# Reciprocal roots of a decoder layer's norms: GpSimd's power operation in place of VectorE's twelve-step chains

## The chip, the core and the metric

One core of one Trainium2 chip runs the whole layer in one launch. The metric is the device time of that launch in microseconds (us); lower is better. Engines are named as the profile names them: PE is TensorE (PEld its weight loads), DVE VectorE, ACT ScalarE, POOL GpSimd, SP SyncE. Each engine runs its own instructions strictly in program order and waits on semaphores.

## What is computed

A post-norm decoder layer over 4 sequences of 1024 tokens, 256 wide:

```python
x1 = layernorm(x + self_attention(x * rsqrt(mean(x*x) + 1.19e-7) * g))   # 16 heads, segments of 128 rows, 16 memory rows
x2 = layernorm(x1 + cross_attention(x1, context))                        # 16 heads, 77 keys
y  = layernorm(x2 + moe(x2) + sigmoid(gate(x2)) * shared_expert(x2))     # top 2 of 8 experts, inner width 352
# layernorm(v) = (v - mean(v)) / sqrt(var(v) + 1e-5), no gain or bias
```

Each of the three layer norms and the root mean square at the head of the self attention needs 1/sqrt of one number per token. Tokens lie on the 128 partitions; a tile of 512 tokens is 4 blocks, so the roots of one tile are an array of 128x4.

## The kernel before

**Tiling.** 4096 tokens are 32 segments of 128 (the self attention's unit) and 8 tiles of 512 (the unit of norms and cross attention). The launch has two programs after one another: `self_attention` (profile 0 to about 1125 us) and `experts` (the rest).

**Order.** The order of work is written out by hand as lists of steps. All engines walk the same list (`ATTENTION`, then `EXPERTS`), and each emits its part of a step. `ORDER` gives the steps of a segment: `g` scales the rope table, `p` projects (PE L1102; DVE L1227 to L1230 rotate, POOL L1043 adds), `r` transposes, `s` makes scores (PE L1124, DVE L1234 takes their maximum as `score_bias`, ACT L1354 exponentiates), `n` normalises (DVE L1241, POOL L1052 and L1054), `t`, `m`, `a`, `y` finish the segment. `LAYER` gives the cross attention of the tile before and both of its norms; `mixed` spreads these steps over the segment steps, one after each dot. In the experts part, `combine_steps` gathers expert outputs with POOL's indirect DMAs (L1531), adds them on DVE (L1686), and norms and stores a tile: `fs` (sums), `fr` (root), `fn` (scaling, ACT L366, output DMA). The shared expert of the last four tiles runs between those steps: `up` (PE L1558), `hi` (DVE L1645), `down` (PE L1568).

**The root steps.** 32 of them: 8 for the root mean square (`sr`, one per tile, split in three parts put between steps of the segment), 8 for each of the two norms of the layer (`n1r`, `n2r`, three parts each), 8 final ones (`fr`, in one piece). All run on DVE by `rsqrt_steps`: a bit trick for the first guess (L326 to L328) and three Newton rounds of three instructions (L331 to L333), then `shift` for a norm (L359) or a scale (L1197): 13 instructions on 128x4 arrays, each waiting for the one before it. `norm_sums` (L350) makes mean and variance ahead of it; `norm_scale` (ACT, L366, four instructions of 128x256) applies the result and waits for `shift`. `load(T + 1)` of the next x tile waits on SP for the scaling of an earlier tile, since they share a buffer.

## Time and profile before

| | |
|---|---|
| median of 3 runs | 1657.33 us (1655.93 to 1659.48) |
| the profiled execution, its own time | 1659.04 us |
| its span (first to last instruction) | 1656.8 us |
| mean granted PE clock | 0.946 of full speed |
| PE busy | 1417.0 us, 86% |
| DVE busy | 916.3 us, 55% |
| ACT busy | 835.6 us, 50% |
| POOL busy | 612.3 us, 37% |

Spans of PE end by a model, so a busy PE isn't PE at its peak. In the rows of a timeline, the two numbers ahead are start and length in us, and the bracket holds how long the engine was idle before the row and who ended that.

### The profile page before, as it was taken

The numbers are of one execution on the slowest core, as the hardware profiler recorded it, in microseconds if no ns is written. First come the engines' busy times: TensorE is split into PE (matmuls) and PEld (weight loads), VectorE is DVE, ScalarE is ACT, GpSimd is POOL, SyncE is SP. The second block draws the span as 40 slices with busy tenths as digits, with TensorE's granted clock in tenths as the row PEclk, the third lists the DMA queues.
The fourth block names the chain that finished last, engine by engine and source line by source line (L and its number), as shares of the span: only waits on it lengthen the run. The fifth ranks groups of instructions, "written<-read, shape, count | busy, mean of one in ns | idle before, by whom it ended". The sixth has DMA issues, their size and how long they took to land. (4 is left out here: it accounts for less than half of the span.)

```text
span 1656.8 us, 30152 instructions
## 1 busy us (share of the span) xinstructions
PE 1417.0 (86%) x10360; PEld 1006.9 (61%) x10360; DVE 916.3 (55%) x2391; ACT 835.6 (50%) x2367; POOL 612.3 (37%) x631
## 2 busy tenths in 40 slices
PE   3889988799998879979897899898778899999975
PEld 1556566567656656756565576566346577767643
DVE  5554564664656466466646565653343544566465
ACT  4546555555655555555445556455234444444422
POOL 1444443344444334433434444342342051221070
PEclk9999999899999989999999899898889999999988
DMA  6080101000110100011001001000841353344241
GB/s 193 2 275 20 38 20 49 33 21 19 64 38 20 50 32 21 20 64 39 13 26 63 19 21 47 19 11 27 304 178 48 105 198 100 115 145 137 90 137 42
DMA packets 101537, 118.60 MB, mean 72 GB/s; under 512 B 17943, under 2 KB 90180, under 8 KB 101393
## 3 DMA queue, kind: packets, MB, share of 16 engines
q1 hardware_dynamic: 81376, 75.80, 14.2%
q10 hardware_dynamic: 13872, 24.09, 4.4%
q0 software_dynamic: 6144, 16.79, 3.1%
q8 instruction: 91, 1.49, 0.4%
q14 instruction: 54, 0.43, 0.1%
HBM read 64.61 MB, written 52.04 MB: 70 GB/s over the span
## 5 line engine op out<-in xcount | busy, mean ns | idle before, releaser
L1354 ACT ACTIVATE probs<-ps_s,score_bias 128x144 f32<-128x144 f32 x512 | 187.6, 378 | 232.2 <-DVE score_bias L1234 232.1
L1102 PE MATMUL ps_work<-w_qkv_split,x_transposed_split 128*128 128x512 f16 x1152 | 287.3, 390 | 14.8 <-DVE x_transposed_split L1215 8.7
L1043 POOL TENSOR_TENSOR roped<-rot_cos,rot_sin 128x512 f32<-128x512 f32 x128 | 163.7, 1280 | 235.0 <-DVE rot_sin L1230 234.9
L1102 PEld LDWEIGHTS ps_work<-w_qkv_split,x_transposed_split 128*128 128x128 f16 x1152 | 112.3, 101 | 132.5 <-issue 34.5
L1052 POOL TENSOR_TENSOR probs<-probs,sum_reciprocal 128x512 f32<-128x512 f32 x128 | 137.7, 1076 | 138.1 <-DVE sum_reciprocal L1241 138.1
L1227 DVE TENSOR_TENSOR rot_cos<-ps_work,rope_scaled 128x512 f32<-128x512 f32 x128 | 87.7, 685 | 85.9 <-PE ps_work L1102 85.3
L1531 POOL DMA_INDIRECT x_scores<-values_by_expert,pair_place x64 | 61.9, 968 | 178.4 <-DMA values_by_expert<-pairs_out 127.3
L1234 DVE TENSOR_REDUCE score_bias<-ps_s 128x4 f32<-128x576 f32 x128 | 96.3, 752 | 54.5 <-PE ps_s L1124 53.3
L542 POOL TENSOR_TENSOR x_scores<-x_scores,x_max 128x1232 f32<-128x1232 f32 x32 | 72.3, 2260 | 144.1 <-DVE x_max L729 144.1
L1631 DVE SCALAR_TENSOR_TENSOR silu_gate<-ps_m,silu_gate 128x352 f32<-128x352 f32 (+2 forms) x102 | 57.2, 561 | 120.6 <-PE ps_m L1595 65.0
L1720 ACT ACTIVATE silu_gate<-ps_m 128x352 f32<-128x352 f32 (+2 forms) x102 | 50.3, 493 | 108.6 <-PE ps_m L1558 68.8
L1354 ACT ACTIVATION_READ_ACCUMULATOR probs<-ps_s,score_bias 128x1 f32 x512 | 103.9, 203 | 0.0
L1246 DVE SCALAR_TENSOR_TENSOR ads_out_transposed_split<-ps_work,ads_out_transposed_split 128x512 f16<-128x512 f32 x64 | 43.8, 690 | 108.1 <-ACT ads_out_transposed_split L1370 107.8
L1124 PE MATMUL ps_s<-k_transposed,q_transposed 64*128 64x144 f32 x1024 | 100.2, 315 | 0.0
L1365 ACT COPY probs_transposed<-ps_work 128x512 f32<-128x512 f32 x128 | 76.4, 597 | 42.1 <-PE ps_work L1130 39.4
L1614 PE MATMUL ps_m<-w_down_split,x_then_y 128*128 (+1 forms) x702 | 90.6, 274 | 7.7 <-DVE pairs_transposed_split L1664 6.4
L1162 PE MATMUL ps_work<-w_out_split,ads_out_transposed_split 128*128 128x256 f16 x768 | 94.2, 273 | 2.5 <-ACT x_probs_transposed L867 1.9
L1058 POOL TENSOR_TENSOR expert_weights_split<-expert_weights,expert_weights_split 128x768 f16<-128x768 f32 x27 | 44.4, 1645 | 138.2 <-ACT expert_weights L1330 138.2
L1595 PE MATMUL ps_m<-w_gate_split,pairs_transposed_split 128*128 x468 | 83.6, 315 | 9.2 <-ACT pairs_out L1759 7.5
L1124 PEld LDWEIGHTS ps_s<-k_transposed,q_transposed 64*128 64x128 f32 x1024 | 72.1, 191 | 31.3 <-issue 31.3
L1162 PEld LDWEIGHTS ps_work<-w_out_split,ads_out_transposed_split 128*128 128x128 f16 x768 | 74.5, 98 | 24.1 <-issue 3.9
L1144 PE MATMUL ps_work<-mem_probs_transposed,mem_v_blocks 64*128 64x128 f32 x512 | 46.1, 330 | 49.9 <-ACT mem_probs_transposed L1361 47.2
(230 smaller groups left out, 3131.4 us busy)
## 6 DMA issues: line engine op xcount, KB each, us to landing
expert_split<-expert_weights_split ACTq DMA_DIRECT2D x27, 384.0 KB, 2.6
tokens_by_expert<-zero_rows SPq DMA_DIRECT2D x2, 4992.0 KB, 25.2
x_then_y<-tokens_by_expert SPq DMA_DIRECT2D x78, 128.0 KB
values_by_expert<-pairs_out SPq DMA_DIRECT2D x78, 128.0 KB
x_then_y<-in_x SPq DMA_DIRECT2D x8, 512.0 KB, 4.4
x_rows<-x_heads_then_x SPq DMA_DIRECT2D x8, 512.0 KB, 4.9
x_split_rows<-x_transposed_split SPq DMA_DIRECT2D x8, 512.0 KB, 2.7
x_split_loaded<-x_split_rows SPq DMA_DIRECT2D x8, 512.0 KB, 6.4
```

What stands on the lines that cost most here:

```text
L542: pool.tensor_tensor(x, x, bcast(c.mx[:, t % 2, :].rearrange("p (g h) -> p g h", g=KD), 3, NCTX), ALU.subtract).then_inc(c.s_sub, 1)
L1043: pool.tensor_tensor(roped[:, k, :, :].rearrange("p h (s j) -> p s h j", s=2), rot_a[:, k % 2, :].rearrange("p (s h j) -> p s h j", s=2, h=8),
L1052: pool.tensor_tensor(prob[:, heads, 0:SEG], prob[:, heads, 0:SEG], bcast(rc[:, heads], 2, SEG), ALU.mult).then_inc(s_norm, 1)
L1102: ins = pe.matmul(at, xT[:, s % 2, zx, h, :], wqkv[:, zw, h, ch * 512:(ch + 1) * 512], start=(h == 0 and z == 0), stop=(h == KD - 1 and z ...
L1124: ins = pe.matmul(ps_s[:, z, p * NK:(p + 1) * NK], qT[half, cur, 2 * k + p, :], kt[half, cur, 2 * k + p, :], start=False, stop=(p == 1))
L1162: ins = pe.matmul(at[:, 0:D], oT[:, zo, 4 * k + j, :], wo[:, zw, 4 * (j // 2) + 2 * k + j % 2, :], start=(j == 0 and z == 0), stop=(j == 3 ...
L1227: dve.tensor_tensor(rot_a[:, k % 2, :].rearrange("p (q j) -> p q j", q=16), at.rearrange("p (q j) -> p q j", q=16), bcast(cos, 1, 16), ALU ...
L1234: dve.tensor_reduce(nm[:, 4 * k:4 * k + 4].rearrange("p (h z) -> p z h", z=2), ps_s[:, :, 0:2 * NK].rearrange("p z (h k) -> p z h k", h=2) ...
L1354: ins = act.activation(prob[:, 4 * k + h, :], ps_s[:, h % 2, (h // 2) * NK:(h // 2 + 1) * NK], ACT.Exp, bias=nm[:, 4 * k + h:4 * k + h + 1 ...
L1365: act.copy(pT[:, 4 * k:4 * k + 4, :], at.rearrange("p (h t) -> p h t", h=4)).then_inc(drained, 1)
L1595: ins = pe.matmul(ps_m[:, u % 4, 0:I], xq[:, q % 2, zx, k, :], w_e, start=(k == 0 and p == 0), stop=(k == KD - 1 and p == 2))
L1614: ins = pe.matmul(at[:, 0:D], hQ[0:m, q % 2, zh, n * P:(n + 1) * P], w_t, start=(n == 0 and p == 0), stop=(n == len(IT) - 1 and p == 2))
```

## The change

Every root becomes `(v + eps) ** -0.5` on POOL: an addition, then a `tensor_tensor` with `ALU.pow` against an array `half` that holds -0.5. A norm adds two more POOL instructions for `shift`. Each waits for the one before it on a semaphore. The parts of a root step are one step now, and the lists of steps change with it: `n1r0 . n1r1 . n1r2 .` becomes `n1r .`, and `sr` stands once after the ninth step of its segment. The scale of 1/1024 in the root mean square moves into the ACT square ahead of it. DVE's `gain` step and ACT's scaling wait for POOL's semaphores in place of the DVE chain's.

```diff
-LAYER = (". . n1s0 . n1s1 . n1a . n1r0 . n1r1 . n1r2 . n1n . . . tx0 . tx1 . . ...
+LAYER = (". . n1s0 . n1s1 . n1a . n1r . n1n . . . tx0 . tx1 . . ...
...
-                steps = steps[:6] + [("sr", T + 1, 0)] + steps[6:11] + [("sr", T + 1, 1)] + steps[11:16] + [("sr", T + 1, 2)] + steps[16:]
+                steps = steps[:9] + [("sr", T + 1)] + steps[9:]
...
-def rsqrt_steps(dve, chain, out, var, eps, tmp_a, tmp_b, part=None):
-    if part in (None, 0):
-        chain.then(dve.tensor_scalar(tmp_a, var, eps, None, ALU.add))
-        chain.then(dve.tensor_scalar(tmp_b.bitcast(I32), tmp_a.bitcast(I32), 1, None, ALU.logical_shift_right))
-        chain.then(dve.tensor_scalar(out.bitcast(I32), tmp_b.bitcast(I32), -1.0, MAGIC, ALU.mult, ALU.add))
-    for n in range(3):
-        if part in (None, n):
-            chain.then(dve.tensor_tensor(tmp_b, out, out, ALU.mult))
-            chain.then(dve.scalar_tensor_tensor(out=tmp_b, in0=tmp_b, scalar=-0.5, in1=tmp_a, op0=ALU.mult, op1=ALU.mult))
-            chain.then(dve.scalar_tensor_tensor(out=out, in0=tmp_b, scalar=1.5, in1=out, op0=ALU.add, op1=ALU.mult))
...
+def norm_root(pool, buffers, half, s_root, n):
+    _, ag, rstd, shift = buffers
+    pool.tensor_scalar(rstd[:, :], ag[:, :, 1], LN_EPS, None, ALU.add).then_inc(s_root, 1)
+    pool.wait_ge(s_root, ROOT_STEPS * n + 1)
+    pool.tensor_tensor(rstd[:, :], rstd[:, :], half[:, :], ALU.pow).then_inc(s_root, 1)
+    pool.wait_ge(s_root, ROOT_STEPS * n + 2)
+    pool.tensor_tensor(shift[:, :], ag[:, :, 0], rstd[:, :], ALU.mult).then_inc(s_root, 1)
+    pool.wait_ge(s_root, ROOT_STEPS * n + 3)
+    pool.tensor_scalar(shift[:, :], shift[:, :], -1.0, None, ALU.mult).then_inc(s_root, 1)
...
+    if kind == "n1r" or kind == "n2r":
+        n = 2 * T + (kind == "n2r")
+        pool.wait_ge(c.s_chain, (n + 1) * LN_STEPS)
+        norm_root(pool, c.ln, c.half, c.s_root, n)
...
-        act.wait_ge(c.s_chain, (2 * T + 1) * LN_STEPS)
+        act.wait_ge(c.s_root, ROOT_STEPS * (2 * T + 1))
...
+            pool.memset(c.half[:, :], -0.5).then_inc(s_half, 1)
...
+                elif kind == "sr":
+                    T = step[1]
+                    own = slice(T * NB, T * NB + NB)
+                    pool.wait_ge(s_half, 1)
+                    pool.wait_ge(s_sq, (T + 1) * NB)
+                    pool.tensor_scalar(rstd[:, own], ms[:, own], RMS_EPS * RMS_SCALE ** 2, None, ALU.add).then_inc(s_rms, 1)
+                    pool.wait_ge(s_rms, 2 * T + 1)
+                    pool.tensor_tensor(rstd[:, own], rstd[:, own], c.half[:, :], ALU.pow).then_inc(s_rms, 1)
...
                 if kind == "gain":
                     n = step[1]
                     if n % NB == 0:
+                        dve.wait_ge(s_rms, 2 * (n // NB + 1))
...
-                    act.activation(square[:, :], c.xy[:, T % 3, b, :], ACT.Square, scale=float(D) ** -0.5,
+                    act.activation(square[:, :], c.xy[:, T % 3, b, :], ACT.Square, scale=RMS_SCALE * float(D) ** -0.5,
...
+                if kind == "fr":
+                    g, h = step[1:]
+                    pool.wait_ge(s_final, FINAL[g, h])
+                    norm_root(pool, ln_final, c.half, s_froot, g * GT + h)
...
-                if kind == "fr":
-                    for part in range(3):
-                        norm_root(dve, final, ln_final, part)
...
-                    act.wait_ge(s_final, FINAL[g, h])
+                    act.wait_ge(s_froot, ROOT_STEPS * (T + 1))
```

## Rows read from the trace of the kernel before

**Rows 1.** A stretch of attention: PE, PEld, DVE, ACT, POOL busy us (count), PE clock, DMA.
```profile
160.00:460.00 300.00, 267.56 (x2001) 190.65 (x2000) 175.11 (x464) 166.84 (x505) 125.88 (x126) 0.95 0.11 36
```

**Rows 2.** Waits of the whole run: total us, times, longest.
```profile
ACT probs L1354 <- DVE score_bias L1234: 232.1, 119, 6.3
```

**Rows 3.** A line's instructions: count, ns min/median/max.
```profile
L332 DVE SCALAR_TENSOR_TENSOR rms_tmp_b<-rms_tmp_b,rms_tmp_a x24: 161/163/1257, 17.5 to 962.1; 128x4 f32<-128x4 f32 x24
```

**Rows 4.** Timeline around a root mean square's first part.
```profile
206.71 0.19 DVE L326 TENSOR_SCALAR rms_tmp_a<-mean_square 128x4 f32<-128x4 f32 x1
207.07 1.28 POOL L1043 TENSOR_TENSOR roped<-rot_cos,rot_sin 128x512 f32<-128x512 f32 x1
207.19 1.19 DVE L328 TENSOR_SCALAR rms_reciprocal<-rms_tmp_b 128x4 int32<-128x4 int32 x1
209.00 0.76 DVE L1234 TENSOR_REDUCE score_bias<-ps_s 128x4 f32<-128x576 f32 x1
212.17 2.25 POOL L542 TENSOR_TENSOR x_scores<-x_scores,x_max 128x1232 f32<-128x1232 f32 x1 [3.82 <-DVE x_max L729]
212.52 1.76 PE L618 MATMUL ps_work<-identity,x_scores 128*128 128x128 f32 x7 [4.21 <-ACT x_scores L862]
```

**Rows 5.** Timeline around the first norm of tile 1.
```profile
308.82 0.38 DVE L350 BATCH_NORM_AGGREGATE ln_mean_var<-ln_stats 128x2 f32<-128x6 f32 x4
312.38 1.26 POOL L1043 TENSOR_TENSOR roped<-rot_cos,rot_sin 128x512 f32<-128x512 f32 x1 [4.43 <-DVE rot_sin L1230]
312.47 1.19 DVE L332 SCALAR_TENSOR_TENSOR ln_tmp_b<-ln_tmp_b,ln_tmp_a 128x4 f32<-128x4 f32 x1
317.83 0.76 DVE L1234 TENSOR_REDUCE score_bias<-ps_s 128x4 f32<-128x576 f32 x1
320.06 2.07 ACT L366 ACTIVATE x_then_y<-x_then_y,ln_shift,ln_rstd 128x256 f32<-128x256 f32 x4
322.53 2.08 PE L1144 MATMUL ps_work<-mem_probs_transposed,mem_v_blocks 64*128 64x128 f32 x16 [7.87 <-ACT mem_probs_transposed L1361]
```

**Rows 6.** Timeline around second norms, of tile 0 and of tile 1.
```profile
277.38 0.76 DVE L1234 TENSOR_REDUCE score_bias<-ps_s 128x4 f32<-128x576 f32 x1
279.61 2.07 ACT L366 ACTIVATE x_heads_then_x<-x_then_y,ln_shift,ln_rstd 128x256 f32<-128x256 f32 x4
286.49 0.42 ACT L1318 ACTIVATE x_squared<-x_then_y 128x256 f32<-128x256 f32 x1 [2.68 <-DMA x_then_y<-in_x]
...
419.93 1.04 POOL L1052 TENSOR_TENSOR probs<-probs,sum_reciprocal 128x512 f32<-128x512 f32 x1 [5.92 <-DVE sum_reciprocal L1241]
423.65 2.07 ACT L366 ACTIVATE x_heads_then_x<-x_then_y,ln_shift,ln_rstd 128x256 f32<-128x256 f32 x4 [1.76 <-DVE ln_shift L359]
```

**Rows 7.** POOL's groups: count, busy us, mean ns, idle before.
```profile
L1052 POOL TENSOR_TENSOR probs<-probs,sum_reciprocal 128x512 f32<-128x512 f32 x128 | 137.7, 1076 | 138.1 <-DVE sum_reciprocal L1241 138.1
L1054 POOL TENSOR_TENSOR mem_probs<-probs,sum_reciprocal 128x64 f32<-128x64 f32 x128 | 37.5, 293 | 0.0
```

**Rows 8.** Timeline of the routed experts: the layer's last norm, a final root.
```profile
1291.07 2.08 ACT L366 ACTIVATE x_heads_then_x<-x_then_y,ln_shift,ln_rstd 128x256 f32<-128x256 f32 x4 [1.84 <-DVE ln_shift L359]
...
1455.62 0.39 ACT L1738 ACTIVATE pairs_transposed_split<-ps_m 128x256 f16<-128x256 f32 x1
1457.50 0.42 DVE L1664 SCALAR_TENSOR_TENSOR pairs_transposed_split<-ps_m,pairs_transposed_split 128x256 f16<-128x256 f32 x1
```

**Rows 9.** Timeline of the last 60 us.
```profile
1605.05 6.43 PE L1568 MATMUL ps_m<-w_down_split,hidden_shared 128*128 128x256 f16 x36 [6.09 <-DVE hidden_shared L1645]
1605.33 0.95 POOL L1531 DMA_INDIRECT x_scores<-values_by_expert,pair_place  x1 [0.30 <-issue]
1648.87 0.17 DVE L326 TENSOR_SCALAR ln_final_tmp_a<-ln_final_mean_var 128x4 f32<-128x4 f32 x1
1651.45 2.07 ACT L366 ACTIVATE out_tile<-acc,ln_final_shift,ln_final_rstd 128x256 f32<-128x256 f32 x4 [10.60 <-DVE ln_final_shift L359]
```

**Rows 10.** POOL's waits: total us, times, longest.
```profile
POOL silu_gate L1504 <- POOLq L893: 12.4, 1, 12.4
```

More of the change, by code:

```diff
@@ L134, in attention_steps @@
     for step in segment_steps(-1):
-        work += [("sr", 0, 0), ("sr", 0, 1), ("sr", 0, 2), step] if step[0] == "gain" else [step]
+        work += [("sr", 0), step] if step[0] == "gain" else [step]
     own = []
@@ L272 @@
 LO = numbered(EXPERTS, {"hi": 1})
-FINAL = {step[1:]: n + RSQRT_STEPS + 1 for step, n in numbered(EXPERTS, {"add": 1, "fs": 2 * NB, "fr": RSQRT_STEPS + 1}).items()
-         if step[0] == "fr"}
+FINAL = {step[1:]: n for step, n in numbered(EXPERTS, {"add": 1, "fs": 2 * NB, "fr": 0}).items() if step[0] == "fr"}
 SIL = 3
@@ L350, in norm_sums @@
         dve.bn_aggr(ag[:, t, :], st[:, t, :]).then_inc(chain.sem, 1)
-def norm_root(dve, chain, buffers, part):
-    _, ag, rstd, ta, tb, shift = buffers
-    if part == 0:
-        dve.wait_ge(chain.sem, chain.at)
-    rsqrt_steps(dve, chain, rstd[:, :], ag[:, :, 1], LN_EPS, ta[:, :], tb[:, :], part)
-    if part == 2:
-        chain.then(dve.scalar_tensor_tensor(out=shift[:, :], in0=ag[:, :, 0], scalar=-1.0, in1=rstd[:, :], op0=ALU.mult, op1=ALU.mult))
+def norm_root(pool, buffers, half, s_root, n):
[7 more added lines that the diff above has]
+    pool.tensor_scalar(shift[:, :], shift[:, :], -1.0, None, ALU.mult).then_inc(s_root, 1)
 def norm_scale(act, buffers, src, dst, signal):
-    _, _, rstd, _, _, shift = buffers
+    _, _, rstd, shift = buffers
     for t in range(NB):
@@ L429, in __init__ @@
         self.ln = [sb(f"ln_{part}", shape) for part, shape in (
-            ("stats", [P, NB, 6]), ("mean_var", [P, NB, 2]), ("rstd", [P, NB]), ("tmp_a", [P, NB]), ("tmp_b", [P, NB]),
+            ("stats", [P, NB, 6]), ("mean_var", [P, NB, 2]), ("rstd", [P, NB]),
             ("shift", [P, NB]))]
+        self.half = sb("minus_half", [P, NB])
         self.x1T = self.oxT = self.x2T = sb("x1_transposed", [P, KD, TT])
@@ L467, in __init__ @@
         self.s_kbd = sem("ctx_k_blocks_ready")
-        self.s_chain = sem("attention_chain")
+        self.s_chain = sem("norm_sums_ready")
+        self.s_root = sem("norm_roots_ready")
         self.s_route = sem("router_chain")
@@ L714, in cross_vector @@
         norm_sums(dve, chain, c.ln, c.s_step)
-    if kind == "n1r" or kind == "n2r":
-        norm_root(dve, chain, c.ln, step[2])
     if kind == "cs":
@@ L956, in self_attention @@
         s_sq = sem("squares_ready")
-        s_rms = sem("rms_chain")
+        s_rms = sem("rms_root_ready")
+        s_half = sem("half_ready")
         s_rope = sem("rope_scaled_ready")
@@ L1167, in _ @@
         def _(dve):
-            rms, chain, route, places = Chain(s_rms, dve), Chain(c.s_chain, dve), Chain(c.s_route, dve), Chain(c.s_place, dve)
+            chain, route, places = Chain(c.s_chain, dve), Chain(c.s_route, dve), Chain(c.s_place, dve)
             dve.wait_ge(s_g, 16)
@@ L1189, in _ @@
                                       ).then_inc(s_rope, 1)
-                if kind == "sr":
-                    T, part = step[1:]
-                    own = slice(T * NB, T * NB + NB)
-                    if part == 0:
-                        dve.wait_ge(s_sq, (T + 1) * NB)
-                    rsqrt_steps(dve, rms, rstd[:, own], ms[:, own], RMS_EPS, tmp_a[:, :], tmp_b[:, :], part)
-                if kind == "sr" and step[2] == 2:
-                    rms.then(dve.tensor_scalar(rstd[:, own], rstd[:, own], 1.0 / (QKV_X * QKV_W), None, ALU.mult))
                 if kind == "w":
@@ L1409, in experts @@
         s_final = sem("final_norm_chain")
+        s_froot = sem("final_roots_ready")
         s_step = sem("final_stats_waited")
```

16 lines of the change are left out of this document (7 added, 9 removed).

## The prediction

> **What bounds the kernel now.** I read first the table of stretches. In 300 us of the attention part PE is busy 267.56 and DVE only 175.11 [rows 1]. So neither is full: what can be won is the 11% in which PE stands still, and only where it stands still because of a root. The list of waits says where to look: ACT waits 232.1 us in all, 119 times, for DVE's `score_bias` [rows 2]. That is the link by which DVE work reaches PE: score matmul, maximum on DVE, exponential on ACT, transpose on PE. A root step that stands on DVE just ahead of L1234 is on that link. Then I read timelines around one root of each kind and around the end, where PE gaps are long.
>
> **What goes from DVE.** 32 chains of 13 instructions. Undisturbed, a chain takes 2.58 us (1648.87 to 1651.45, 13 steps of some 0.2 us) [rows 9], 83 us in all. In attention they are disturbed: the median of L332 is 163 ns, its longest 1257 [rows 3]. The row shows by what: DVE's L328 of 4 elements takes 1.19 us and ends with POOL's L1043 (207.07 + 1.28 = 208.35) [rows 4]. DVE is 55% busy, so most of this time is worth nothing; I count it by place.
>
> The Trainium skill (SBUF — State Buffer, section "SBUF: two separate sides") says that VectorE and GpSimd share one port pair as an exclusive lock, and that an operation of VectorE with two SBUF inputs waits for one of GpSimd that reads SBUF. By that rule the trace agrees for L332; it also speaks for a cost the other way, since POOL's roots may hold up DVE's adds, for as long as a root instruction runs.
>
> **What a root costs on POOL.** The trace shows no power and no POOL arithmetic on 128x4. From 128x512 in 1076 ns and 128x64 in 293 ns, 1.75 ns an element, follows 188 ns for 4 [rows 7]. Three plain instructions: 0.56 us. The power lies between a plain 0.19 us and the longest arithmetic that POOL has here, 2.25 us [rows 4]; I take 1.0, near the indirect DMAs of 0.95 us [rows 9], which are also software on that engine. Waits between the four: about 0.1 us each, as between DVE's L1230 and POOL. So 1.9 us a norm (1.0 to 3.2), and 1.4 us a root mean square. 24 x 1.9 + 8 x 1.4 = 57 us on an engine that is 37% busy. It is free where POOL is idle anyway: 3.2 us between the sums (309.20) and L1043 (312.38) [rows 5], 3.82 us after a root mean square [rows 4].
>
> **Root mean squares in attention (7).** [rows 4]: the scores are there, but `score_bias` starts at 209.00, since L326 to L333 stand ahead from 206.71. Without them it starts at about 206.8: 2.2 us earlier. PE idles 4.21 us before L618 in that place, so the gain passes whole. Three places are like this (206, 497, 791 us): 6.6 us. At the other four PE's idle time is partly ended by other work; I take half, 1.1 each: 4.4. The second and third parts of the chain, counted at nothing here, are what a lower time would come from.
>
> **First norms (7).** [rows 5]: `score_bias` at 317.83 has the rotation L1227 to L1230 ahead of it, which could end at 315.6 without the two Newton rounds: 2.2 us of a PE gap of 7.87, at three places (309, 600, 905): 6.6. Moreover the shorter list puts ACT's L366 (2.07 us) ahead of the next exponential, in ACT's idle time instead of at 320.06; up to 2.07 more each, which I leave to the range. Four other places at 0.6: 2.4.
>
> **Second norms (7).** [rows 6]: `score_bias` at 277.38 could start at 275.8, so L366 at 278.0 instead of 279.61, and with it the load of the next x tile, for which ACT waits until 286.49. 1.6 us at three places: 4.8, if POOL's root is ready at 278.0; sums end at 275.5, so it has 2.5 us and takes 1.9. At the places like 423.65 ACT waits for the root itself, 1.76 us, and POOL is busy with L1052 (to 420.97) and L1054 (0.29) until 421.2 [rows 6, 7]; the root would come at 423.1 against 423.61. I take 0.3 each for four: 1.2.
>
> **Start.** The chain of 2.46 us stands between two split passes of the weights on DVE for which PE waits; PE's own work covers half of it: 1.2 us.
>
> **The last two norms of the layer** (in the experts part). ACT's L366 at 1291.07 has waited 1.84 us for DVE [rows 8]; POOL has nothing to do and would be done 1.9 us after the sums (1287.1): 1.5 us. At 1188 POOL's scatters take the gain back: 0.
>
> **Four final roots under the routed experts.** [rows 8]: L1664 could start when L1738 ends (1456.01) and starts at 1457.50 behind the chain. PE's tile there takes 4.06 us against a steady 3.32: 0.74 each, 3.0.
>
> **The tail.** Root 1 (1601.62 to 1604.27): DVE's L1645 and PE's L1568 (1605.05, after 6.09 idle [rows 9]) come 2.6 us earlier. But on POOL `fr` is queued behind the gather of block 12, whose issues run to 1606.3 (1605.33 + 0.95), so `shift` comes at 1608.2 instead of 1604.3, and behind it on ACT are L366 and the silu that frees PE's next bank. PE starts again at about 1611.5, as now: I count -0.3. Roots 2 and 3 find POOL idle: 2.55 each from DVE's path. The last: 2.58 against 1.9, 0.7. Sum 5.5.
>
> **Sum.** 6.6 + 4.4 + 6.6 + 2.4 + 4.8 + 1.2 = 26.0 in attention, 1.2 + 1.5 + 3.0 + 5.5 = 11.2 elsewhere: 37.2. The profiled execution's 1659.0 becomes 1621.8. The median lies 1.7 below that execution: 1620.1, so 1620.
>
> **Rivals.**
> 1. *The next wait takes over.* PE is at 89% in attention; with DVE out of the way the rings of PSUM slots, ACT in its new order, and POOL's roots at places like 423.65 hold PE instead. For it: ACT's L366 now comes earlier, ahead of copies that free slots. Against it: the gaps counted are whole idle times of PE. It leaves the 11.2 and a quarter of 26: 1657.3 - 17.7, about 1640. Chance 0.16.
> 2. *The power is long: slower.* It decides from about 5 us a power: then POOL's idle times of 3.2 to 3.8 us are used up, L1043 comes late, and behind it L1052 and all that PE transposes. At 6 us, a norm takes 6.9 us, 3 over its cover, at 20 places: +60, less some 10 of gains that stay: 1657 + 50 = 1707. For it: nothing in the trace bounds a power on this engine. Against it: the array has 4 elements a partition. Chance 0.11.
> 3. *The first power is held up once.* At the start of the experts POOL waits 12.4 us with no other engine to blame, the only one of its kind above 1 us [rows 10]. Such a wait at the first root (squares ready at 13.8, root needed at 16.8) puts it at 27.6, and 8.3 us on the start in place of the gain: 1630. The Trainium skill (GPSIMD Engine Reference, section "Instruction dispatch") says that the first call to a freshly loaded kernel of that engine pays about 6 us; no row here shows it for arithmetic, and by it the time would be an estimated 1625. Chance 0.06.
> 4. *It does less than it says:* DVE or ACT waits for POOL at the same places as long as the chain took, 1657. Chance 0.04.
>
> The forecast has 0.63; its own range is 1600 to 1636: the power between its ends (+-1.3 us at some 12 places that wait for it), the halves at nothing or whole (+-7), L366's new place (-6), the middle parts of the chains (-8).
>
> **Chances and range.** Faster by over 0.2% (3.3 us, about what a measurement of this kernel tells from no change): 0.63 + 0.16 + 0.06 = 0.85. Same 0.04, slower 0.11. The range reaches over rivals 1 and 3: 1598 to 1648; it leaves out rivals 2 and 4 and about 0.04 below.
>
> **What would show it.** In the profile after: DVE busy lower by 90 to 115 us; POOL up by 57 (35 to 90); one row of the power on 128x4, right at 0.2 to 2.2 us; ACT's wait for `score_bias` shorter by some 20 us; PE's gaps of 7.87 and 4.21 us shorter by 2 and more; PE's tile at the final roots 3.3 instead of 4.06 us; the last `shift` 1.9 us after the sums. It would be wrong if the power's row says 5 us or more, if POOL shows new idle time behind semaphores of its own, or if PE's gaps stand where they were, with ACT or POOL as their end.

## The result and the profile after

The changed kernel takes 1577.06 us (median of 4 runs, 1576.14 to 1580.01) against 1656.63 us before (4 runs, 1654.12 to 1659.48) on the same chip: ratio 0.9522, 95% interval 0.9501 to 0.9543. The gain is 79.6 us, more than twice the 37 us forecast, and the time lies below the range.

The page of the changed kernel: span, then busy time, share of the span and instructions of each engine.

```profile
span 1578.0 us, 29816 instructions
PE 1388.9 (88%) x10360; PEld 987.5 (63%) x10360; DVE 815.7 (52%) x1975; ACT 834.9 (53%) x2367; POOL 665.5 (42%) x744
```

DVE was busy 916.3 us before and POOL 612.3, so DVE has lost 100.6 us and POOL gained 53.2, both as forecast (90 to 115, and 57). PE has lost 28 us of busy time with as many matmuls, which was not forecast.

The same stretch as [rows 1], with the same columns (it holds more work now):

```profile
160.00:460.00 300.00, 282.33 (x2175) 199.21 (x2174) 165.83 (x411) 183.19 (x558) 149.76 (x166) 0.98 0.12 39
```

PE is busy 94% of it instead of 89%, and its clock is 0.98 instead of 0.95. It passes 2175 matmuls instead of 2001.

The roots on POOL, grouped by line (count, busy us, mean ns, idle time before):

```profile
L342 POOL TENSOR_TENSOR ln_rstd<-ln_rstd,minus_half 128x4 f32<-128x4 f32 x16 | 16.6, 1036 | 1.3
L342 POOL TENSOR_TENSOR ln_final_rstd<-ln_final_rstd,minus_half 128x4 f32<-128x4 f32 x8 | 9.1, 1137 | 0.7
L1054 POOL TENSOR_TENSOR rms_reciprocal<-rms_reciprocal,minus_half 128x4 f32<-128x4 f32 x8 | 8.3, 1038 | 0.7
L344 POOL TENSOR_TENSOR ln_shift<-ln_mean_var,ln_rstd 128x4 f32<-128x4 f32 x16 | 3.9, 241 | 1.3
L346 POOL TENSOR_SCALAR ln_shift<-ln_shift 128x4 f32<-128x4 f32 x16 | 3.8, 239 | 1.4
```

The power takes 1.04 us where 1.0 was taken, the plain instructions 0.20 to 0.24 where 0.19 was. So the price of a root was right, and the error is not there.

The wait of [rows 2], and one that is new (us in total, times, longest):

```profile
ACT probs L1347 <- DVE score_bias L1227: 183.1, 112, 5.0
```
```profile
POOL ln_rstd L340 <- DVE ln_mean_var L335: 39.8, 10, 24.2
```

ACT waits 49 us less for the scores' maximum, not the 20 forecast. POOL's wait for the sums is at most 4.0 us long in the attention, and the 24.2 us are a single one in the experts part. No wait of PE for POOL is among its longest ones.

The timeline at the places of [rows 4] and [rows 5]:

```profile
202.82 1.04 POOL L1054 TENSOR_TENSOR rms_reciprocal<-rms_reciprocal,minus_half 128x4 f32<-128x4 f32 x1
202.91 1.37 PE L1143 MATMUL ps_work<-mem_probs_transposed,mem_v_blocks 64*128 64x128 f32 x16 [2.24 <-ACT mem_probs_transposed L1354]
...
293.48 0.38 DVE L335 BATCH_NORM_AGGREGATE ln_mean_var<-ln_stats 128x2 f32<-128x6 f32 x4
293.87 0.76 DVE L1227 TENSOR_REDUCE score_bias<-ps_s 128x4 f32<-128x576 f32 x1
294.25 1.04 POOL L342 TENSOR_TENSOR ln_rstd<-ln_rstd,minus_half 128x4 f32<-128x4 f32 x1
296.10 2.08 ACT L353 ACTIVATE x_then_y<-x_then_y,ln_shift,ln_rstd 128x256 f32<-128x256 f32 x4
301.73 1.16 PE L1143 MATMUL ps_work<-mem_probs_transposed,mem_v_blocks 64*128 64x128 f32 x16
```

The root of the norm runs beside the maximum L1227, which follows the sums at once. Around the root mean square PE stands 2.24 us where it had stood 4.21; behind the norm the matmul L1143 has no idle time ahead of it any more, where PE had stood 7.87 us. The gain forecast at these two places was 2.2 us each.

The first norm of the tail:

```profile
1531.02 0.95 POOL L1529 DMA_INDIRECT x_scores<-values_by_expert,pair_place  x1 [0.30 <-issue]
1532.04 0.22 POOL L340 TENSOR_SCALAR ln_final_rstd<-ln_final_mean_var 128x4 f32<-128x4 f32 x1
...
1534.03 2.07 ACT L353 ACTIVATE out_tile<-acc,ln_final_shift,ln_final_rstd 128x256 f32<-128x256 f32 x4 [9.43 <-POOL ln_final_shift L346]
...
1536.64 2.74 PE L1556 MATMUL ps_m<-x_split_loaded,w_gate_split 128*128 128x512 f16 x6 [6.41 <-ACT silu_gate L1715]
```

This is what was forecast: the root stands behind the gather of block 12, ACT waits for it, and PE stands 6.41 us for the silu behind that.

**Where the time went, by stretch.** The mark is the start of the addition of y on DVE for the second half of a segment. To the last one the kernel before needs 1164.5 us and the changed one 1086.5: 78.0 us, all but 0.8 of the spans' difference. From there to the last result of the routed experts 406.3 and 408.5, and the tail 86.1 and 82.9. So the miss lies in the attention part: 78 us, where the start and the attention together had 27.2.

### The profile page after: what moved, and what is told of

Its sections match the earlier page's. It is cut to its first block and busy times, and to the rows that moved or that the text cites. A ratio compares the mean times of both kernels' runs of the same rounds, so it can differ in the third digit from the quotient of the medians.

```text
span 1578.0 us, 29816 instructions
## 1 busy us (share of the span) xinstructions
PE 1388.9 (88%) x10360; PEld 987.5 (63%) x10360; DVE 815.7 (52%) x1975; ACT 834.9 (53%) x2367; POOL 665.5 (42%) x744
## 5 line engine op out<-in xcount | busy, mean ns | idle before, releaser
L1101 PE MATMUL ps_work<-w_qkv_split,x_transposed_split 128*128 128x512 f16 x1152 | 284.0, 387 | 16.2 <-DVE x_transposed_split L1208 8.7
L1043 POOL TENSOR_TENSOR probs<-probs,sum_reciprocal 128x512 f32<-128x512 f32 x128 | 137.6, 1075 | 124.5 <-DVE sum_reciprocal L1234 124.5
L1227 DVE TENSOR_REDUCE score_bias<-ps_s 128x4 f32<-128x576 f32 x128 | 96.3, 752 | 49.5 <-PE ps_s L1123 49.0
L1593 PE MATMUL ps_m<-w_gate_split,pairs_transposed_split 128*128 x468 | 84.4, 317 | 8.2 <-ACT pairs_out L1754 6.6
L1516 POOL DMA_INDIRECT tokens_by_expert<-x_to_scatter,pair_place x64 | 63.1, 986 | 63.6 <-DVE tile_expert L816 32.5
```

The lines of the kernel that those rows point to most:

```text
L1043: pool.tensor_tensor(prob[:, heads, 0:SEG], prob[:, heads, 0:SEG], bcast(rc[:, heads], 2, SEG), ALU.mult).then_inc(s_norm, 1)
L1101: ins = pe.matmul(at, xT[:, s % 2, zx, h, :], wqkv[:, zw, h, ch * 512:(ch + 1) * 512], start=(h == 0 and z == 0), stop=(h == KD - 1 and z ...
L1227: dve.tensor_reduce(nm[:, 4 * k:4 * k + 4].rearrange("p (h z) -> p z h", z=2), ps_s[:, :, 0:2 * NK].rearrange("p z (h k) -> p z h k", h=2) ...
L1516: pool.indirect_dma_start(pairs_dram[g], bass.IndirectOffsetOnAxis(ap=c.idx[:, g, z, b:b + 1], axis=0), x2g[:, j % 2, t, :], None).then_in ...
L1593: ins = pe.matmul(ps_m[:, u % 4, 0:I], xq[:, q % 2, zx, k, :], w_e, start=(k == 0 and p == 0), stop=(k == KD - 1 and p == 2))
```

## The experiments

The change does two things. It moves the roots to POOL, and it shortens the lists from which the order of all engines is made: n1r and n2r are one step instead of three and four empty places ("." in `LAYER`) are gone, by which `mixed` places each later step of the layer elsewhere against the segments' steps: it deals the segments' steps of a tile out evenly over the empty places of `LAYER`, which are 75 before and 71 now. My terms were made for the first, and the second stood in the range at 6 us. So I separated the two.

The diffs below show only the parts of lines that matter; what stands around them is left out. Those of order_only, rms_on_pool, one_piece, rms_list and layer_list are against the kernel before, that of scale_early against order_only, that of mixed_n2_late against mixed_roots, that of idle_half against idle_chain, that of idle_old_lists against engine_only, and the others against the changed kernel.

### Lists alone, engine alone, and two parts of the engine

**order_only**: new lists, roots on DVE.

```diff
-n1r0 . n1r1 . n1r2 . n1n
+n1r . n1n
-n2r0 . n2r1 . n2r2 . n2n
+n2r . n2n
-steps[:6] + [("sr", T + 1, 0)] + steps[6:11] + [("sr", T + 1, 1)] + steps[11:16] + [("sr", T + 1, 2)] + steps[16:]
+steps[:9] + [("sr", T + 1)] + steps[9:]
+        for part in range(3):
+            norm_root(dve, chain, c.ln, part)
```

> The Newton chains of 12 steps stay on VectorE, in one piece each, but the step lists are those of the changed kernel (one step n1r, n2r and sr in place of three each, which moves the scaling of the norms and all steps after it earlier in their tile, and the root of the mean squares to the ninth place of its segment). The gain to be explained is 79 us, of which about 78 lie in the attention. Theory E (engine: VectorE is relieved of chains that cost it much more than their bare instructions): 1640 to 1660 us, since the chains are still there. Theory O (order: the shorter step lists place the work of the norms and of the cross-attention better): 1580 to 1610 us. Half and half would be near 1620.

1610.06 us (1605.17 to 1611.88), ratio 0.9719 (0.9696 to 0.9742) to 1654.84 on the same chip: 44.8 us without any root moved. Theory E falls in its pure form.

**engine_only**: old lists, roots on POOL.

```diff
+    if (kind == "n1r" or kind == "n2r") and step[2] == 0:
+        norm_root(pool, c.ln, c.half, c.s_root, n)
+                elif kind == "sr" and step[2] == 0:
```

> The roots are taken by GpSimd as in the changed kernel, but the step lists are those of the kernel before: the whole root stands where part 0 stood, and parts 1 and 2 are empty places. Theory E: 1575 to 1600 us, as the changed kernel or nearly. Theory O: 1620 to 1645 us. If the two add up, the gains of this kernel and of the one with the new lists alone sum to about 79 us.

1597.24 us (1594.94 to 1601.12), ratio 0.9652 (0.9628 to 0.9675): 57.6 us. Theory O falls too. The two do not add: 44.8 + 57.6 = 102.4, and together they give 79.6. In the new lists the engine is worth only 1610.1 - 1577.1 = 33 us. My sum of 37.2 stood near that number, but it had been read from the old lists, where the answer was 57.6. Why the two do not add is read from PE's waits below: both take away the same ones.

**final_on_dve**: the changed kernel with the eight final roots on DVE.

```diff
-                if kind == "fr":
-                    pool.wait_ge(s_final, FINAL[g, h])
-                    norm_root(pool, ln_final, c.half, s_froot, g * GT + h)
+                if kind == "fr":   # in VectorE's list
+                    for part in range(3):
+                        newton_root(dve, final, ln_final, part)
```

> The changed kernel, with only the eight final norms' roots back on VectorE as Newton chains. By the terms of the prediction (four roots under the routed experts 3.0, tail 5.5) it should be about 8 us slower than the changed kernel, 1585 us. By the theory that these roots gave nothing in the end, because in the routed part the time came back in the next tile and in the tail GpSimd's queue of gathers stood ahead of the first root: within 2 us of 1577, or up to 3 us faster.

1582.94 us (1581.93 to 1586.12), ratio 0.9569 (0.9549 to 0.9588). Against the changed kernel's 1577.1 that is 5.9 us (by the ratios, as the chips differ, 7.8), which is nearer to the prediction's 8.5 than to the other theory. The profile says where: the tail, from the last result of the routed experts to the end, takes 87.5 us instead of 82.9.

**rms_on_pool**: new lists, only the roots of the mean squares on POOL.

```diff
+                elif kind == "sr":   # in GpSimd's list
+                    pool.tensor_scalar(rstd[:, own], ms[:, own], RMS_EPS * RMS_SCALE ** 2, None, ALU.add).then_inc(s_rms, 1)
+                    pool.wait_ge(s_rms, 2 * T + 1)
+                    pool.tensor_tensor(rstd[:, own], rstd[:, own], half[:, :], ALU.pow).then_inc(s_rms, 1)
```

> The new step lists, with only the roots of the mean squares on GpSimd (scale folded into the squares, no division behind); all layer norms' roots stay on VectorE in one piece. Against the kernel with the new lists alone this prices the seven roots of the mean squares. Prediction's terms: about 11 us less plus 1.2 at the start. Theory E, in proportion of the removed VectorE instructions (13 of 13+12+12 in a tile): a third of the 78, about 25 us less than the new lists alone. Theory O: 5 to 10 us less.

1602.31 us (1597.98 to 1604.87), ratio 0.9677 (0.9653 to 0.9701): 7.8 us under the lists alone, as by theory O, and not the 25 of theory E. So in the new lists the engine's 33 us are 7.8 for the root mean squares, 1602.3 - 1582.9 = 19.4 for the layers' norms, and 5.9 for the final norms (by medians). In the old lists the shares are others, as the table below shows.

### What of the lists

**one_piece**: old lists, Newton chains in one piece at part 0's place.

```diff
-        norm_root(dve, chain, c.ln, step[2])
+        if step[2] == 0:
+            for part in range(3):
+                norm_root(dve, chain, c.ln, part)
```

> The kernel before, step lists unchanged, Newton chains on VectorE, but the whole chain of 12 or 13 steps stands where part 0 stood and parts 1 and 2 are empty. The new lists with Newton chains gave 45 us (1655 to 1610); this run and the next two split that. Theory M (merging: a root in one piece is ready earlier, whatever the rest of the list): about 1610 us. Theory P (position: what counts is that the scaling and all later steps, and the root of the mean squares, stand elsewhere in the lists): 1650 to 1660 us, since no step has moved against PE's. Against the run with GpSimd's roots in the same old lists (1597) it also gives the worth of the engine alone: 13 us by M, over 50 by P.

1656.66 us (1649.8 to 1657.4), ratio 1.0012 (0.9993 to 1.0031). Merging alone gives nothing, though the root is ready earlier. DVE's instructions of the attention's chains take 69.9 us in place of 90.3 (20 longer than 500 ns instead of 43), so some 20 us of DVE's time is saved, and worth nothing in these places: a microsecond of DVE has no one price.

**rms_list**: only the root mean square's step merged and moved.

```diff
-steps = steps[:6] + [("sr", T + 1, 0)] + steps[6:11] + [("sr", T + 1, 1)] + steps[11:16] + [("sr", T + 1, 2)] + steps[16:]
+steps = steps[:9] + [("sr", T + 1)] + steps[9:]
```

> The kernel before, with only the step of the root of the mean squares in one piece at the ninth place of its segment; the layers' list is the old one with split norm roots, all on VectorE. In the run with both new lists, 37 of its 43 us of attention gain fell into the second segment of each tile, where this root stands. If that gain is local to the root of the mean squares: 1615 to 1625 us. If it came from the shifted layer list (cross-attention steps that stand beside the same segment): 1645 to 1655 us.

1639.69 us (1634.87 to 1643.55), ratio 0.9923 (0.9896 to 0.995) to 1653.53: 13.8 us. It lies between the two ranges expected, so neither explanation holds alone.

**layer_list**: only `LAYER` shortened.

```diff
-n1r0 . n1r1 . n1r2 . n1n
+n1r . n1n
-n2r0 . n2r1 . n2r2 . n2n
+n2r . n2n
```

> The kernel before, with only the layers' list changed: one step for each norm's root and so four empty places fewer per tile, which moves every step behind them; the root of the mean squares stays in three parts, all on VectorE. If the two lists' gains add: 1655 minus (45 minus the gain of the run before). By a gain local to the root of the mean squares: 1640 to 1650 us. By the shifted layer list: 1612 to 1622 us.

1618.97 us (1614.21 to 1624.4), ratio 0.979 (0.9757 to 0.9823): 34.6 us. The two lists add: 13.8 + 34.6 = 48.4 against 44.8. Most of the gain comes from the layers' list. Neither list had a place in my sum.

**scale_early**: both new lists, Newton roots, but four empty places more behind each scaling.

```diff
-n1r . n1n
+n1r . n1n . . . .
-n2r . n2n
+n2r . n2n . . . .
```

> Newton roots on VectorE in one piece and the new place of the root of the mean squares, as in the run with both new lists (1610). But behind each norm's scaling (n1n and n2n) stand four more empty places, so that only root and scaling are early and all later steps of the layer stand about where they stood before. Theory S (the early scaling is what brings the gain): 1608 to 1615 us. Theory C (the gain comes from the later steps, the cross-attention's scores above all, which stand elsewhere against the segments' steps): 1635 to 1645 us, as with the root of the mean squares alone moved (1639.7).

1620.65 us (1618.48 to 1622.46), ratio 0.9784 (0.9748 to 0.9819). It lies between the theories. Of the 29.6 us between the root mean square's list alone (1639.7) and both (1610.1) the places put back take 10.6; 19.0 remain with later steps near their old places. As four places a norm outnumber the two that the change removed (79 in all, against 75 in the old list), the first steps behind the scaling now stand about as far behind their old places as the new list had put them ahead. So this split is rough and doesn't isolate the early scaling.

### Is it VectorE's time, or the latency of the roots?

**idle_chain**: the changed kernel, and at each of the attention's 24 roots a chain on DVE that nobody waits for.

```diff
+    if kind == "n1r" or kind == "n2r":
+        idle_chain(dve, c, 13)   # 13 Newton steps on scratch tiles, behind norm_sums
+                if kind == "sr":
+                    idle_chain(dve, c, 13)
```

> The changed kernel with GpSimd's roots, and beside them at each of the attention's 24 roots a Newton chain of 13 steps on VectorE over scratch tiles, for whose result nobody waits. It is extra work and changes no output. With the same lists, Newton roots in the attention cost 27 us (1610.1 against 1582.9). Theory V (VectorE's time: the chain holds up the scores, rotations and splits queued behind it): 1600 to 1608 us. Theory L (latency: PE waited for the roots themselves, which GpSimd has sooner): 1577 to 1583 us.

1608.16 us (1605.11 to 1609.94), ratio 0.9709 (0.9673 to 0.9745), against 1578.21 for the changed kernel on the same chip: 30.0 us for work whose result nobody reads. With awaited chains the cost was 27. So the latency of the roots is worth nothing that these runs can tell; what the awaited chains cost is VectorE's time. The chain beside a power, in this kernel's timeline (start, us, engine, line):

```profile
303.35 1.04 POOL L356 TENSOR_TENSOR ln_rstd<-ln_rstd,minus_half 128x4 f32<-128x4 f32 x1
303.51 0.16 DVE L325 TENSOR_SCALAR idle_a<-idle_ones 128x4 f32<-128x4 f32 x1
...
304.11 0.16 DVE L330 TENSOR_TENSOR idle_b<-idle_root 128x4 f32<-128x4 f32 x1
304.31 0.16 DVE L331 SCALAR_TENSOR_TENSOR idle_b<-idle_b,idle_a 128x4 f32<-128x4 f32 x1
```

No step is held up by the power that runs from 303.35 to 304.39.

**idle_old_lists**: the same in the old lists.

```diff
+    if (kind == "n1r" or kind == "n2r") and step[2] == 0:
+        idle_chain(dve, c, 13)
+                if kind == "sr" and step[2] == 0:
+                    idle_chain(dve, c, 13)
```

> GpSimd's roots in the lists of the kernel before (1597.2 alone), and at each of the attention's 24 roots a Newton chain of 13 steps on VectorE over scratch tiles, for whose result nobody waits; extra work that changes no output. With waited-for Newton chains in the same places the time was 1656.7 (final roots on VectorE too, some 6 us of it). Theory V (VectorE's time alone): 1645 to 1655 us. Theory L (in the old lists the latency of the roots counts as well): about 1627, the 30 us that the idle chains cost in the new lists, or less.

1661.55 us (1659.52 to 1662.62), ratio 1.0042 (1.0026 to 1.0059) to 1653.74. With GpSimd's roots in these lists the ratio was 0.9652, so the idle chains cost 0.039 of 1654, or 64.5 us, and eat the whole gain. That is even 6.5 us above the range of theory V, and 35 above what theory L gave. The same 312 steps (some 70 us of DVE's busy time) cost 64 us there and 30 in the new lists. So the price of these chains depends on the order: 0.9 us for each of their microseconds in the one and 0.45 in the other. And it depends on the place, as one_piece shows: there 20 us less were worth nothing in the old order.

**idle_half**: 6 steps instead of 13 in the new lists.

```diff
-        idle_chain(dve, c, 13)
+        idle_chain(dve, c, 6)
```

> The changed kernel with idle chains of 6 steps in place of 13 at each of the attention's 24 roots (nobody waits for them, no output changes). The whole idle chain cost 30 us (1608.2 against 1578.2 on the same chip). Proportional to the steps: 1578 + 30 x 6 / 13, about 1592 us. A point from which it counts (VectorE has idle time to absorb the first 1.2 us at most roots): 1578 to 1583 us. Set mostly by the first instructions, which wait for GpSimd: 1598 to 1608 us.

1589.84 us (1586.38 to 1593.84), ratio 0.96 (0.9575 to 0.9625). Against the changed kernel's 0.9533 (on the chip of the whole idle chain) that is 11 us, against its 0.9522 it is 13. Proportional to the steps would be 14. So the first 6 steps at a root are not free; fewer were not tried.

### Three equal tiles in each kernel

One row of the table of stretches for each kernel, from the end of segment 7 to that of segment 19. All hold the same three tiles and 2890 matmuls (2889 recorded in one). Columns: stretch, us, then busy us (count) of PE, PEld, DVE, ACT, POOL, then PE's clock, DMA share, GB/s. The kernel before:

```profile
305.87:738.92 433.05, 382.53 (x2890) 273.76 (x2888) 251.12 (x656) 243.57 (x735) 183.69 (x186) 0.95 0.11 35
```

order_only, engine_only, and the changed kernel:

```profile
298.74:704.09 405.35, 376.73 (x2890) 268.08 (x2888) 242.83 (x655) 243.17 (x735) 183.79 (x186) 0.97 0.12 38
```
```profile
294.39:700.51 406.12, 375.43 (x2890) 267.21 (x2888) 218.82 (x538) 243.43 (x735) 197.57 (x216) 0.97 0.11 38
```
```profile
290.53:684.42 393.89, 371.06 (x2890) 265.48 (x2888) 220.47 (x538) 242.62 (x735) 197.75 (x216) 0.98 0.12 39
```

idle_chain and idle_old_lists:

```profile
299.62:702.47 402.85, 372.57 (x2890) 265.44 (x2888) 242.53 (x655) 242.93 (x735) 197.96 (x216) 0.98 0.12 38
```
```profile
311.18:742.71 431.53, 382.88 (x2889) 273.33 (x2888) 243.14 (x656) 243.78 (x735) 197.65 (x216) 0.95 0.11 35
```

From before to after the tiles take 39.2 us less: PE's idle time falls from 433.05 - 382.53 = 50.5 to 22.8 us, which is 27.7, and the same matmuls take 11.5 us less. Fewer idle times, and a clock that goes from 0.95 to 0.98, go together. (Busy time times clock, the same work at full clock, is 363 us before and 364 after.) The two idle kernels have DVE equally busy (242.53 and 243.14) and differ by 28.7 us.

PE's waits in this stretch name what went (us in total, times, longest). Before:

```profile
PE ps_work L1144 <- ACT mem_probs_transposed L1361: 20.7, 5, 7.9
PE ps_work L630 <- DVE x_scores L723: 6.1, 2, 3.1
PE ps_s L1120 <- ACT probs L1354: 4.9, 5, 1.6
PE ps_s L1120 <- ACT k_transposed L1344: 4.7, 7, 0.9
PE ps_work L618 <- ACT x_scores L862: 4.2, 1, 4.2
```

order_only:

```profile
PE ps_work L1145 <- ACT mem_probs_transposed L1360: 9.6, 8, 2.2
PE ps_s L1121 <- ACT probs L1353: 6.9, 3, 2.3
```

engine_only (of its waits for `x_scores` 1.9 us are left):

```profile
PE ps_work L1143 <- ACT mem_probs_transposed L1354: 11.3, 6, 3.3
```

The changed kernel:

```profile
PE ps_work L1143 <- ACT mem_probs_transposed L1354: 10.7, 8, 3.0
PE ps_s L1119 <- ACT k_transposed L1337: 3.8, 5, 0.9
```

The waits for `x_scores` (6.1 and 4.2 us), which belong to the cross-attention, are gone from the longest ones with the lists alone: the score steps of the cross-attention (cs) stand elsewhere against the chains on DVE. The engine alone leaves 1.9 of them. The wait for `mem_probs_transposed` halves with the lists (20.7 to 9.6), halves with the engine (to 11.3), and stays there with both (10.7). So each edit alone takes away most of these 31 us, and the second finds little left of them: this is where the gains of 44.8 and 57.6 us overlap.

The same waits tell the two idle kernels apart. idle_old_lists has these, of which idle_chain has none among its longest (its wait for `mem_probs_transposed` is 12.0 us, here 11.7):

```profile
PE ps_work L649 <- DVE x_scores L742: 8.8, 2, 4.4
PE ps_work L637 <- ACT x_scores L881: 5.6, 1, 5.6
```

These 14.4 us are half of the 28.7 by which the two differ. PE's busy time, with a clock of 0.95 instead of 0.98, is 10.3 more.

The time of the tiles 1 to 7, summed over their first, second, third and fourth segments, from the same marks in each trace:

```
                 first  second  third  fourth
before           252.5   295.2  236.7   221.9
one_piece        247.4   304.8  236.4   217.6
order_only       245.0   258.1  237.0   226.8
engine_only      234.0   273.9  236.8   209.2
after            224.4   250.2  237.6   221.0
idle_chain       239.2   256.1  237.7   230.8
idle_old_lists   249.6   303.5  237.2   218.4
```

The root mean square stands in the second segment, the first norm in the first, the second norm in the fourth. The third has no root and hardly moves in these seven (in scale_early, whose steps stand elsewhere again, it is 249.5). The new lists put some steps over to the fourth segment, so a single column is to be compared only within one pair of lists.

### Better than both

**mixed_roots**: the routed half's roots and the tail's first on DVE, the other three on POOL.

```diff
+ON_DVE = [(0, h) for h in range(GT)] + [(1, 0)]
+                if kind == "fr" and step[1:] in ON_DVE:       # VectorE
+                if kind == "fr" and step[1:] not in ON_DVE:   # GpSimd
```

> A try at a better version: the changed kernel, with the final norms' roots of the routed half and the first of the tail back on VectorE as Newton chains, and the last three of the tail on GpSimd. With all eight on VectorE the routed stretch was 3.0 us shorter (283.8 against 286.8), the first scaling of the tail 4.7 us earlier, and the last one 5.2 us later than with all eight on GpSimd. If these add: 1571 to 1574 us. If the 3.0 us are taken back where the tail begins, and GpSimd's queue of gathers sets the tail: 1577 us, as the changed kernel.

1572.16 us (1569.75 to 1575.95), ratio 0.9521 (0.949 to 0.9552). The tail takes 79.6 us where all on DVE took 87.5 and all on POOL 82.9. As the kernel before ran at 1653.53 here, the ratio doesn't tell it from the changed kernel; the next run does better.

**mixed_n2_late**: the same, with five empty places between the second norm's root and its scaling (one in the changed kernel, three in the one before).

```diff
-n2r . n2n
+n2r . . . . . n2n
```

> A try at a better version: the version with final roots split between the engines (1572.2), and for the second norm the old spacing (root in one piece on GpSimd at part 0's place, four empty places more ahead of its scaling); the first norm has the new one. The sum over the fourth segments of seven tiles was 209 us with GpSimd's roots in the old list and 221 in the new one. If that is local to the second norm: 1560 to 1565 us. If it only mirrors steps moved between segments: 1572 to 1590 us, since four places more shift the other steps back toward the old list.

1569.48 us (1568.57 to 1572.25), ratio 0.9479 (0.9445 to 0.9514), and the changed kernel once more beside it:

> The changed kernel once more, on the same chip as the three beside it, so that they can be compared directly: 1577 us, within 3.

1578.21 us (1575.21 to 1583.18), ratio 0.9533 (0.9493 to 0.9572). On one chip the new version is 8.7 us faster than the changed kernel and 86.3 faster than the one before (1655.77), with no overlap of the runs. Of the 8.3 us between the two spans, 4.7 stand at the last mark of the attention (1083.1 and 1087.8), 2.7 in the tail (79.8 and 82.5), and 0.9 in the experts between. With mixed roots alone the mark was at 1084.1, so the list itself gives about 1 at most, and no run shows that it gives anything: kernels with the attention of the changed one have this mark at 1084.1, 1086.3, 1086.5 and 1087.8. The time of 1569.5 lies between the two ranges expected. The fourth segments fall from 221.0 to 209.9, while the second and third rise from 248.3 to 256.0 and from 237.7 to 241.2. The first scaling of the tail in mixed_n2_late:

```profile
1521.41 2.08 ACT L383 ACTIVATE out_tile<-acc,ln_final_shift,ln_final_rstd 128x256 f32<-128x256 f32 x4 [3.35 <-DVE ln_final_shift L376]
```

It stands 33.0 us behind the last result of the routed experts; in the changed kernel 39.0, with ACT idle 9.43 us ahead of it instead of 3.35.

## Why the prediction was wrong

**The sign, the engine and the price of a root** were right. The power was taken at 1.0 us and measures 1.04; DVE and POOL changed as said; no wait for POOL is among PE's longest. Of the rivals none came: the longest power is 1.50 us, far from the 5 of rival 2. The start has no held-up power (the first runs at 13.89 us, 1.04 long), so rival 3 did not come. The Trainium skill (GPSIMD Engine Reference, section "Instruction dispatch") gives about 6 us for a first call; the trace shows none at this one. PE's idle times were not refilled by the next wait, as rival 1 would have it: of 50.5 us in three tiles 22.8 are left.

**The step that failed first is the worth of each attention term**, the 26.0 us. In the lists in which they were read, the engine alone gives 1164.5 - 1107.6 = 56.9 us of attention. By term, from the traces of before and engine_only:

```
                    forecast   measured
root mean squares      11.0       25.6   (7 segments that hold one, the first in tile 0)
first norms             9.0       18.5   (252.5 - 234.0)
second norms            6.0       12.7   (221.9 - 209.2)
```

Each is 2.1 to 2.3 times the forecast. The link from DVE to PE was right and the size off. Two places show how, the segment of [rows 4] and that of [rows 5], in the kernel before and in engine_only, with the columns of [rows 1]:

```profile
192.55:234.78 42.23, 37.00 (x258) 24.51 (x258) 26.16 (x57) 20.97 (x60) 18.42 (x16) 0.92 0.06 20
187.31:225.05 37.74, 34.84 (x258) 22.61 (x258) 21.03 (x44) 20.93 (x60) 19.63 (x18) 1.00 0.07 22
```
```profile
305.87:341.73 35.86, 27.06 (x197) 18.52 (x195) 18.81 (x50) 19.85 (x62) 14.47 (x17) 0.90 0.07 23
294.39:327.84 33.45, 29.76 (x197) 19.89 (x195) 13.96 (x38) 19.83 (x62) 16.15 (x21) 0.85 0.08 25
```

PE's gaps there in engine_only, 4.21 and 7.87 us before:

```profile
204.97 1.09 PE L611 MATMUL ps_work<-identity,x_scores 128*128 128x128 f32 x8 [1.92 <-ACT x_scores L853]
307.57 1.83 PE L1143 MATMUL ps_work<-mem_probs_transposed,mem_v_blocks 64*128 64x128 f32 x13 [2.76 <-ACT mem_probs_transposed L1354]
```

At the root mean square the 2.2 us were right for PE's idle time (5.2 to 2.9 us), and as much again came from the clock: the same 258 matmuls take 34.84 us instead of 37.00. At the first norm 5.1 us of idle time went instead of 2.2 (8.8 to 3.7), but the same 197 matmuls take 2.7 us more at a lower clock. The points of the prediction that failed:
- "Three places are like this (206, 497, 791 us)", "At the other four places ... I take half, 1.1 each", and 0.6 and 0.3 for the others. The segments of the seven root mean squares give 4.6, 4.5, 4.7, 3.9, 4.7, 2.0 and 1.3 us. Five of seven give more than the 2.2 granted to the best three. In the trace of before, the places at 91, 353 and 643 us have gaps of PE of 3.81, 3.05 and 3.04 us in the 10 us behind the root's start, and the one at 791 none above 1.0.
- "The second and third parts of the chain, counted at nothing here". They are two thirds of the steps. The idle chains show that steps cost, waited for or not: 6 a root 11 to 13 us, 13 a root 30. And the 2.2 us for two Newton rounds at the first norm were too little, where 5.1 us of idle time went.
- PE's clock, which had no term. [rows 1] shows 0.95, and I read it as a fact of the kernel. Over the tiles it rises as PE's idle times go. Around the gap of [rows 5], in the table of stretches of the kernel before:

```profile
310.00:320.00 10.00, 4.66 (x32) 2.76 (x29) 9.43 (x23) 3.40 (x17) 3.85 (x5) 0.98 0.02 7
320.00:330.00 10.00, 7.47 (x72) 6.71 (x73) 2.32 (x4) 5.18 (x14) 2.43 (x3) 0.68 0.00 0
330.00:340.00 10.00, 10.00 (x59) 5.93 (x58) 3.35 (x8) 7.89 (x26) 6.89 (x8) 1.00 0.01 2
```

PE stood more than half of the first 10 us, and the clock is 0.68 in the next 10: a part of it was spent at 1.2 GHz instead of 2.4. DVE is 94% busy in the stretch in which PE stands, where its average over the 300 us is 58%. In the changed kernel the same place lies in the second of these stretches:

```profile
285.00:295.00 10.00, 8.31 (x49) 4.84 (x47) 8.63 (x35) 5.50 (x20) 3.55 (x6) 0.87 0.25 79
295.00:305.00 10.00, 10.00 (x93) 6.95 (x91) 5.22 (x13) 7.98 (x29) 7.54 (x11) 0.96 0.01 3
```

The two stretches have 0.87 and 0.96 where the kernel before has 0.98 and 0.68. The clock doesn't follow the length of each gap: in engine_only, where this gap is only 2.76 us, it is still 0.66 in 305.00:315.00. Over the three tiles the clock's share is 382.53 - 375.43 = 7.1 of the 26.9 us that the engine alone gives, and 11.5 of 39.2 for the whole change. So on the average over tiles a gap removed was worth its length and 0.36 to 0.42 of that again (7.1 of 19.8, 11.5 of 27.7); at the two single places above it was 0.9 more and 0.5 less.

**The second step that failed is the shorter list.** It was counted as "L366's new place (-6)" in the range. Alone it is worth 44.8 us, and on top of the engine 1597.2 - 1577.1 = 20.1. I had followed one step, the scaling, to its new place, and not the layer's later steps, which `mixed` moves too. They include those of the cross-attention on DVE, and [rows 4] shows the root's chain among them (the wait of 4.21 us for `x_scores`). The two failures add up: 56.9 + 21 = 78 us of attention.

**Start:** forecast 1.2, measured 0.5 to the first mark (82.79 and 82.30), which is less than two executions of the changed kernel differ (82.30 and 83.14). **Experts:** forecast 1.5 + 3.0 + 5.5 = 10.0, in the traces 0.8. The tail gives 3.2: the first scaling comes 5.4 us later (39.0 against 33.6 behind the last result), 1.5 more than the 3.9 in the prediction, and the last one 3.9 earlier (76.8 against 80.7). The term that was -0.3 was too mild. The 3.0 under the routed experts and the 1.5 of the layer's last norm, in the same stretch, can't be found: that stretch took 285.2 us before, and 286.8 and 282.7 in two profiled executions of the changed kernel. A saving of 4.5 us is about what two traces of one kernel differ by there, and stays open. Measured in whole times, the eight final roots are worth 5.9 to 7.8 us against 8.5.

**The signs.** ACT's wait is shorter by 49 us, not 20. That isn't the lists' doing: with the engine alone it is 186.0 us, 46 less, and with the lists alone 208.8. It was mis-sized like the terms above. The last shift ends 2.0 us after its sums (1.9 said). PE's tile at the first final root, from one start of its gate matmuls to the next (L1595 before, L1593 after), takes 3.33 us instead of 4.06, as said.

**Contention.** The prediction named a possible cost of POOL's roots for DVE's steps. None showed for the power: in idle_chain 110 steps of the idle chains begin while a power runs, 99 of them with two SBUF inputs, and the longest takes 0.17 us. By the Trainium skill (SBUF — State Buffer, section "SBUF: two separate sides") such a step waits for a GpSimd instruction that reads SBUF until that ends. The trace agrees for GpSimd's large arithmetic: in the kernel before every one of the 43 chain steps over 500 ns starts while L1043 (25), L1052 (14) or L542 (4) runs, and ends 0.02 to 0.03 us behind it. Of the 43, 24 have two SBUF inputs and 19 one. It disagrees for the power, where the measurement decides. The cost that did show is the other way round, in the last section.

**What stays open:** what makes the other half of the difference between 0.9 us for a microsecond of DVE in the old order and 0.45 in the new; PE's waits for `x_scores` are the one half. Also what sets the clock at single places. A list in which only the cross-attention's steps are moved was not tried.

## What to carry to other kernels

An edit to a list from which a planner spreads the work over all engines is two edits: price and test the reorder by itself, with the old instructions, as the first experiment. Where a chain of small instructions stands on the engine through which the bounding engine is fed, its whole busy time can be at stake, waited for or not (here 0.45 and 0.9 us of time for each microsecond of the idle chains, and nothing for the 20 us that one_piece saved), and the average share of that engine doesn't say so: look at its share in the stretches where the bounding engine stands. And allow for what PE's clock gives back when its gaps go: here 7.1 and 11.5 us over three tiles, but with either sign at single places. When two edits take away the same waits, their gains do not add: look at which waits each leaves.

## What the runs showed of the hardware

- GpSimd's power on 128x4 takes 1.04 us, four to five times a plain instruction of that size (0.20 to 0.24 us), and does not hold up VectorE's small steps, two inputs or not.
- GpSimd's small instructions are stretched where VectorE runs a large one with two SBUF inputs. In the changed kernel, where the addition took 0.22 us at the tail's first norm:

```profile
1559.00 1.17 POOL L340 TENSOR_SCALAR ln_final_rstd<-ln_final_mean_var 128x4 f32<-128x4 f32 x1 [8.73 <-DVE ln_final_mean_var L335]
1559.41 1.45 DVE L1643 TENSOR_TENSOR hidden_shared<-silu_gate,hidden_shared 128x512 f16<-128x512 f32 x2
1560.26 1.50 POOL L342 TENSOR_TENSOR ln_final_rstd<-ln_final_rstd,minus_half 128x4 f32<-128x4 f32 x1
```

The addition ends 0.08 us behind the first of the two instructions of L1643 (1559.41 and 0.68 long). Five root instructions in this kernel run beside L1643, and they are the ones that are stretched most: the shift's product at 1107.43 (0.83 us), the additions at 1547.73 and 1559.00 (0.51 and 1.17), and the powers behind these (1.34 and 1.50). That L1643 is the cause is read from the overlaps alone; no run moved it.
